# Ranking and scattering the tokens tile by tile during attention, with b_v folded into b_proj on the chip and V evicted by ScalarE

**Profile.** The page is one execution under the profiler, slowest core; times in us unless marked ns, Lnnn a source line. Parts: engine busy times, 40 slices in busy tenths (PEclk is TensorE's granted clock), DMA queues, the critical chain, the costliest instruction groups (busy, mean ns, idle before and its releaser), DMA issues.

```text
span 1294.1 us, 36289 instructions; the slowest of 8 cores (1253.5 to 1294.1 us)
## 1 busy us (share of the span) xinstructions
PE 1041.6 (80%) x11129; PEld 751.4 (58%) x11129; DVE 873.1 (67%) x1715; ACT 701.9 (54%) x1757; POOL 245.9 (19%) x286
## 2 busy tenths in 40 slices
PE   0487899899989987631579999999999999997661
PEld 0265565565656554421567777777777777777210
DVE  0037888888888888731137787777877777773584
ACT  0134454554555454400666666666666666665695
POOL 3010021111112111217100011111111100003365
PEclk9998999999999997675689999999999999999875
DMA  9990223133332128544476799999999988888523
GB/s 161 202 217 14 53 64 67 50 70 66 80 67 67 50 50 156 106 105 174 127 131 106 132 174 166 170 158 159 153 176 159 157 145 136 141 149 181 196 114 130
DMA packets 43976, 161.10 MB, mean 124 GB/s; under 512 B 9360, under 2 KB 10512, under 8 KB 35600
## 3 DMA queue, kind: packets, MB, share of 16 engines
q0 software_dynamic: 26560, 126.79, 54.2%
q1 hardware_dynamic: 17232, 32.01, 8.3%
HBM read 220.55 MB, written 27.13 MB: 191 GB/s over the span
## 4 chain that ended last, share of the span: by engine, by line
PE 55%; DVE 14%; issue 12%; DMA 7%; ACT 7%; another core or an unknown queue 2%; ACTq 2%; DVEq 1%; SPq 1%; POOL 1%; POOLq 0%
PE p L1005 23%; PE p L1026 15%; DVE nmax L610 3%; DMA ones<-ones_bf 3%; ACT junk L1115 3%; DVE p_s L606 2%; DVE probT L570 2%; PE p_misc L464 2%; PE p_misc L446 2%; PE p_av L423 2%; DVE xn L635 2%; PE p_pt L407 2%; PE p_f L353 1%; DMA xg<-xg_scratch 1%
## 5 line engine op out<-in xcount | busy, mean ns | idle before, releaser
L1087 ACT ACTIVATE ht<-p,b1t 128x128 f32 x736 | 269.2, 372 | 186.1 <-PE p L1005 142.5
L1178 DVE TENSOR_TENSOR y<-p,y 128x1024 f32<-128x1024 f32 x208 | 254.7, 1224 | 110.8 <-PE p L1026 106.7
L547 ACT ACTIVATE prob<-p_s,nmax 128x384 bf16<-128x384 f32 x256 | 146.4, 577 | 206.6 <-DVE nmax L610 206.6
L1026 PE MATMUL p<-wo,ht 128*128 128x512 bf16 x896 | 230.0, 379 | 3.1 <-ACT ht L1087 1.4
L1165 DVE COPY wcopy<-wring 128x1024 bf16 x368 | 139.1, 421 | 86.1 <-PE p L1005 71.8
L1005 PE MATMUL p<-xgT_a,wring 128*128 128x128 bf16 x2048 | 142.3, 221 | 20.8 <-ACT xgT_a L1108 16.6
L1005 PEld LDWEIGHTS p<-xgT_a,wring 128*128 128x128 bf16 x2048 | 127.9, 99 | 48.5 <-issue 22.1
L1005 PEld LDWEIGHTS p<-xgT_a,wcopy 128*128 128x128 bf16 x2048 | 122.0, 98 | 23.4 <-issue 3.2
L1005 PE MATMUL p<-xgT_a,wcopy 128*128 128x128 bf16 x2048 | 130.8, 219 | 2.8 <-issue 2.8
L610 DVE TENSOR_REDUCE nmax<-p_s 128x1 f32<-128x384 f32 x256 | 129.9, 548 | 0.1
L1005 PE MATMUL p<-xgT_b,wcopy 128*128 128x128 bf16 x1792 | 116.0, 224 | 6.5 <-issue 4.0
(11 more groups left out here) (144 smaller groups left out, 1366.5 us busy)
## 6 DMA issues: line engine op xcount, KB each, us to landing
wring<-w_steps POOLq DMA_DIRECT2D x64, 1024.0 KB
xn<-x_own SPq DMA_DIRECT2D x16, 512.0 KB, 3.6
xn<-beta POOLq DMA_DIRECT2D x16, 512.0 KB, 5.3
xe_scratch<-xn SPq DMA_DIRECT2D x16, 512.0 KB, 2.9
wo<-wo_pairs POOLq DMA_DIRECT2D x16, 512.0 KB, 19.1
xg_scratch<-x1b SPq DMA_DIRECT2D x23, 256.0 KB, 30.6
xg<-xg_scratch SPq DMA_DIRECT2D x23, 256.0 KB
xT<-x_t POOLq DMA_DIRECT2D x9, 512.0 KB, 8.9
```

Of the source, the lines that this page charges most:

```text
L547: e.activation(t_prob[:, p0:p0 + W3], p_s[m0][:, 0:W3], AF.Exp, bias=t_nmax[:, m0:m0 + 1], accum_out=t_den[:, d0:d0 + 1]).then_inc(s_ex, 1)
L1026: mm = e.matmul(p_y[u % 2][:, half * 512:(half + 1) * 512], piece(2 * g + i2, t), t_wo[:, c0:c0 + 512], start=(i2 == 0), stop=(i2 == 1))
L1087: e.activation(h_out, p_win(n), AF.Gelu, bias=b_in).then_inc(s_gel, 1)
L1178: e.tensor_tensor(y, p_y[u % 2], y, op=ALU.add).then_inc(s_ya, 1)
```

**Timings so far.**

| | before |
|---|---|
| time, median of 3 | 1294.12 us |
| the profiled execution: time | 1295.67 us |
| the profiled execution: span of its slowest core | 1294.1 us |
| spans of the 8 cores | 1253.5 to 1294.1 us |
| granted TensorE clock, mean of cores | 0.927 to 0.944 of full speed |
| PE busy | 1041.6 us (80%) |
| DVE busy | 873.1 us (67%) |
| ACT busy | 701.9 us (54%) |
| POOL busy | 245.9 us (19%) |
| chain that ended last | PE 55%, DVE 14%, issue 12%, DMA 7%, ACT 7% |
| HBM read, written | 220.55 MB, 27.13 MB |

**Computes.**

```python
def _L0_attn_ref(x, W_attn, b_attn, W_proj, b_proj):      # x: (2, 8192, 1024) f32, 16 heads of 64
    q, k, v = jnp.split(x @ W_attn + b_attn, 3, axis=-1)   # then split in heads
    scores = jnp.einsum('bhtd,bhsd->bhts', q, k) / 8
    # causal and local: j <= i and j >= i - 256
    attn = jax.nn.softmax(jnp.where(mask, scores, -jnp.inf), axis=-1)
    out = jnp.einsum('bhts,bhsd->bhtd', attn, v)           # then heads joined
    return out @ W_proj + b_proj

def _L0_ffn_ref(x, Wr, W1, b1, Wo, bo, gamma, beta):       # 8 experts, 1024 -> 4096 -> 1024
    expert_idx = jnp.argmax(jax.nn.softmax(x @ Wr.T, axis=-1), axis=-1)
    inter = 0
    for e in range(8):
        mask = (expert_idx == e)[:, None]
        inter = inter + mask * jax.nn.gelu(x @ W1[e] + b1[e], approximate=False)
    y = inter @ Wo + bo + x
    return layernorm(y, eps=1e-12) * gamma + beta

x = layernorm(x + _L0_attn_ref(...))
x = layernorm(x + _L0_ffn_ref(x, ...))
```

**Modification.**

- Each tile's tokens are ranked one pass later, beside attention. GpSimd makes the one-hot rows and their running sum, TensorE two matmuls of 8 columns into a spare corner of the bank of the transposed probabilities, VectorE reads the rank out. GpSimd works out the row, expert * 2048 + rank, and scatters the tile at once. Only the last tile is left for after attention.
- The windows are fetched by 23 indirect gathers from GpSimd (6 buffers instead of 4); a row of a slot that has no token comes from one block of 128 zero rows, so the 23 zero stores are gone. The scatters of the token numbers move behind the loads of steps 2 and 3.
- The table work after attention gives the gather's rows first. VectorE evicts every second transposed window and makes its weight copies of step 0 before and between them. ScalarE runs one Gelu on a single column ahead of the expert part.
- b_v is taken from V. It is split into two bf16 parts, multiplied with W_proj by 32 matmuls of 512 columns in the first tile, and added to the broadcast b_proj. ScalarE then evicts V with a plain copy.

```diff
 def attn_sync(e):
-        e.dma_start(t_bv[:], bcast_src(d_ba, 2048, C)).then_inc(q_setup, 16)
+        e.dma_start(t_bvc[:], bass.AP(d_ba.tensor, 2048, [[1, 128], [128, NKC]]),
+                    allow_slow_non_contiguous=True).then_inc(q_setup, 16)
...
-        e.wait_ge(s_zero, 1)
-        for j in range(NP):
-            e.dma_start(d_xg[j * 128:(j + 1) * 128, :], t_x1b[:, 15 * C:16 * C]
-                        ).then_inc(q_zero, 16)
+        e.dma_start(d_xg[ZROW:ZROW + 128, :], zero_rows).then_inc(q_zero, 16)
...
 def attn_gpsimd(e):
+            if t == 0:
+                e.wait_ge(s_bpv, 2)
...
+            if t >= 2:
+                attn_count(e, t - 2)
...
+                if t >= 2:
+                    attn_scatter(e, t - 2, xg_top)
...
+        attn_scatter(e, NTT - 1, xg_top)
+    def attn_scatter(e, u, xg_top):
+        e.wait_ge(s_rkr, u + 1)
+        e.tensor_scalar(t_slot[:, u:u + 1], t_idx[:, u:u + 1], float(EROWS),
+                        t_rank[:, u:u + 1], op0=ALU.mult, op1=ALU.add).then_inc(s_slot, 1)
+        e.wait_ge(s_slot, u + 1)
+        e.wait_ge(s_xc, u + 1)
+        e.indirect_dma_start(
+            d_xg, IndirectOffsetOnAxis(ap=t_slot[:, u:u + 1], axis=0),
+            t_x1b[:, (u % NX1) * C:(u % NX1 + 1) * C].bitcast(I32), None,
+            bounds_check=xg_top, oob_is_err=False).then_inc(q_sc[u % NX1], 16)
 def attn_tensor(e):
+                if i == 4 and t >= 2:
+                    attn_rank(e, t - 2)
...
+                if t == 0 and i in (2, 5):
+                    attn_bias_v(e, (i - 2) // 3)
+    def rank_mms(e, out, u):
+        e.matmul(out, t_ustr[:], t_oh[:, u * NE:(u + 1) * NE], start=True, stop=False)
+        e.matmul(out, t_ones[:], t_cum[:, u * NE:(u + 1) * NE],
+                 start=False, stop=True).then_inc(s_rkm, 1)
+    def attn_bias_v(e, half):
+        e.wait_ge(s_bv, 4)
+        e.wait_ge(q_wp[half], 32)
+        if half == 1:
+            e.wait_ge(s_bpv, 1)
+        for kc in range(2 * NKC):
+            w0 = half * 4096 + kc % NKC * 512
+            mm = e.matmul(p_misc[:], bvx[:, kc * 128:(kc + 1) * 128], t_wp[:, w0:w0 + 512],
+                          start=(kc == 0), stop=(kc == 2 * NKC - 1))
+        mm.then_inc(s_bvm, 1)
 def attn_vector(e):
+                if i == 4 and t >= 2:
+                    attn_rank_read(e, p_rk, t - 2)
...
-                if i in PROJ_AT and t < NTT - 2:
-                    f = 24 + 6 * t + PROJ_AT.index(i)
-                    if f % 12 >= 8:
-                        attn_keep_v(e, f)
 def attn_keep_v(e, f):
-        e.tensor_tensor(t_vring[:, v0:v0 + 512], f_bank(f)[:],
-                        t_bv[:, half * 512:(half + 1) * 512], op=ALU.add).then_inc(s_ve, 1)
+        e.copy(t_vring[:, v0:v0 + 512], f_bank(f)[:]).then_inc(s_ve, 1)
+    def attn_count(e, u):
+        e.wait_ge(s_arg, 4 * u + 4)
+        e.tensor_scalar(t_oh[:, u * NE:(u + 1) * NE], k_iota, t_idx[:, u:u + 1], None,
+                        op0=ALU.is_equal).then_inc(s_oh, 1)
+        e.wait_ge(s_oh, 2 * u + 2)
+        e.tensor_tensor(t_cum[:, (u + 1) * NE:(u + 2) * NE], t_cum[:, u * NE:(u + 1) * NE],
+                        t_oh[:, u * NE:(u + 1) * NE], op=ALU.add).then_inc(s_oh, 1)
 def ffn_gpsimd(e, xg_top):
-        for t in range(NTT):
+        e.wait_ge(q_zero, 16)
+        for i in range(NX1):
+            e.wait_ge(q_sc[i], 16 * (NTT // NX1))
+        for j in range(NP):
+            e.wait_ge(s_tb, TB_STAT if j < NE else TB_DYN)
+            if j >= NXG:
+                e.wait_ge(s_xt, j - NXG + 1)
             e.indirect_dma_start(
-                d_xg, IndirectOffsetOnAxis(ap=t_slotp[:, t:t + 1], axis=0),
-                t_x1b[:, t * C:(t + 1) * C], None,
-                bounds_check=slot_top, oob_is_err=False).then_inc(q_sc, 16)
+                t_xg[:, (j % NXG) * C:(j % NXG + 1) * C].bitcast(I32), None,
+                d_xg, IndirectOffsetOnAxis(ap=t_row[:, j:j + 1], axis=0),
+                bounds_check=xg_top, oob_is_err=True).then_inc(q_gx[j % NXG], 16)
...
         for s in range(2, NSTEP):
             w_next(e, s)
+            if s in (2, 3):
...
+                for t in range(8 * (s - 2), 8 * (s - 1)):
+                    e.indirect_dma_start(
+                        d_perm, IndirectOffsetOnAxis(ap=t_slotc[:, t:t + 1], axis=0),
+                        t_ids[:, t * 16:(t + 1) * 16], None,
+                        bounds_check=row_top, oob_is_err=False).then_inc(q_pm, 16)
 def ffn_evict(e, j):
         e.wait_ge(s_xt, j + 1)
-        e.copy(xg_tile(j), p_t[j % 4]).then_inc(s_xe, 1)
+        if j % 2 == 0:
+            e.copy(xg_tile(j), p_t[j % 4]).then_inc(s_xe[0], 1)
+        else:
+            e.tensor_copy(xg_tile(j), p_t[j % 4]).then_inc(s_xe[1], 1)
 def ffn_vector(e):
+        for d in range(NWC):
+            ffn_copy(e, 0, d, woff, addr)
+        ffn_evict(e, 1)
+        for k in range(NP):
+            if k % 2 == 1 and k + 2 < NP:
+                ffn_evict(e, k + 2)
+            d = NWC + k - NE - 1
+            if NWC <= d < NDYN:
+                ffn_copy(e, 0, d, woff, addr)
```

More of the change, by code:

```diff
@@ L36 @@
 PIECE = 2304
-NXG = 4
-NTAB = 38
+NXG = 6
+NX1 = 4
+EROWS = TCORE
+ZROW = NE * EROWS
+NTAB = 34
+TB_STAT = 15
+TB_DYN = 25
 NKC = 8
@@ L81, in build_program @@
         np.arange(NDYN), 128 * np.arange(NE), 128 * np.arange(NDYN),
-        2048 + 128 * (np.arange(NDYN) % 2)]).astype(np.float32)
+        2048 + 128 * (np.arange(NDYN) % 2), TCORE * np.arange(NE)]).astype(np.float32)
     tok_np = np.repeat(np.arange(TCORE).reshape(NTT, 128).T, 16, axis=1).astype(np.int32)
     tok_rows = nc.inline_tensor(np.ascontiguousarray(tok_np), "tok_rows").ap()
-    cst = nc.inline_tensor(np.tile(row_f32[None, :], (128, 1)), "cst_f32").ap()
+    lane = np.arange(128, dtype=np.float32)[:, None]
+    cst_np = np.concatenate([np.tile(row_f32[None, :], (128, 1)), lane], axis=1)
+    cst = nc.inline_tensor(np.ascontiguousarray(cst_np.astype(np.float32)), "cst_f32").ap()
+    zero_rows = nc.inline_tensor(np.zeros((128, C // 2), dtype=np.int32), "zero_rows").ap()
     ident_f32 = nc.inline_tensor(np.eye(128, dtype=np.float32), "ident_f32").ap()
@@ L116, in build_program @@
     k_pad = t_cst[:, 125:140]
+    k_e2048 = t_cst[:, 140:148]
+    k_lane = t_cst[:, 148:149]
     t_perm = at("perm", [128, NTT], I32)
@@ L126, in build_program @@
     t_masks = at("masks_sb", [128, 3 * W3], BF16)
-    t_bv = at("bv_bc", [128, C], F32)
+    t_bvc = at("bv_col", [128, NKC], F32)
+    t_bvh = at("bv_hi", [128, NKC], BF16)
+    t_bvl = at("bv_lo", [128, NKC], BF16)
     t_bp = at("bp_bc", [128, C], F32)
@@ L153, in build_program @@
     t_wp = at("wp", [128, 8192], BF16)
-    t_x1b = at("x1b", [128, NTT * C], BF16)
-    assert cursor[0] == 196608
+    t_x1b = at("x1b", [128, NX1 * C], BF16)
+    cursor[0] = 194560
+    t_oh = at("oh", [128, NTT * NE], BF16)
+    t_cum = at("cum", [128, (NTT + 1) * NE], BF16)
+    t_rank = at("rank", [128, NTT], F32)
+    t_slot = at("slot", [128, NTT], I32)
+    t_gj = at("table_junk", [128, 1], F32)
+    t_rj = at("rank_junk", [128, NE], F32)
+    assert cursor[0] <= 196608
     cursor[0] = RING
@@ L171, in build_program @@
     q_w = [sem(f"q_w{i}") for i in range(4)]
-    s_zero = sem("s_zero")
+    s_oh = sem("s_oh")
+    s_rkm = sem("s_rkm")
+    s_rkr = sem("s_rkr")
+    s_slot = sem("s_slot")
+    q_sc = [sem(f"q_sc{i}") for i in range(NX1)]
     s_eps = sem("s_eps")
     s_bqs = sem("s_bqs")
+    s_gt = sem("s_gt")
+    s_bv = sem("s_bv")
+    s_bvm = sem("s_bvm")
+    s_bpv = sem("s_bpv")
     s_fm = sem("s_fm")
@@ L402, in attn_prob_t @@
             e.wait_ge(s_pe, n)
+        if n >= 21 and n % 8 == 5:
+            e.wait_ge(s_rkr, n // 8 - 1)
         for h in range(2):
@@ L409, in attn_prob_t, with attn_rank, attn_rank_read @@
         mm.then_inc(s_pt, 1)
+    def attn_rank(e, u):
+        e.wait_ge(s_oh, 2 * u + 3)
+        e.wait_ge(s_pe, min(8 * (u + 2) + 4, NPAIR))
+        rank_mms(e, p_rk, u)
+    def rank_mms(e, out, u):
+        e.matmul(out, t_ustr[:], t_oh[:, u * NE:(u + 1) * NE], start=True, stop=False)
+        e.matmul(out, t_ones[:], t_cum[:, u * NE:(u + 1) * NE],
+                 start=False, stop=True).then_inc(s_rkm, 1)
+    def attn_rank_read(e, ranks, u):
+        e.wait_ge(s_rkm, u + 1)
+        e.scalar_tensor_tensor(t_rj[:], ranks, 1.0, t_oh[:, u * NE:(u + 1) * NE],
+                               op0=ALU.mult, op1=ALU.mult,
+                               accum_out=t_rank[:, u:u + 1]).then_inc(s_rkr, 1)
     def attn_weigh(e, n):
@@ L508, in attn_scalar @@
                         attn_keep_kq(e, f)
+                    else:
+                        attn_keep_v(e, f)
                 if t >= 1 and i == 3:
@@ L514, in attn_scalar @@
                                  scale=-0.5).then_inc(s_rs, 1)
+        e.wait_ge(s_eps, 2)
+        e.activation(t_gj[:], t_eps[:, 0:1], AF.Gelu).then_inc(s_gt, 1)
         ffn_scalar(e)
@@ L551, in attn_vector @@
     def attn_vector(e):
```

(102 more changed lines are left out.)

123 lines of the change are left out of this document (47 added, 76 removed).

**Forecast.** The prediction took the handover from attention to the experts, where nothing computes, as the largest thing acted on. From 1294 us it took 40 (handover), 5 (attention) and 3 (startup) and added 6 (b_v fold): 1252 us, range 1237 to 1270.

**After the run.** New time over old: 1.0098, so slower.

The changed kernel takes 1307.18 us (median of 7 runs, of which six lie between 1302.59 and 1309.46) against 1294.12 us before (7 runs, 1287.42 to 1297.28). The ratio is 1.0098, 95% interval 1.0077 to 1.0119: slower by 1%. The profiled execution took 1308.31 us.

The account below looks back on a forecast made before the run.

Parts of the forecast that it names:

- a handover 40 us shorter: From attention to the experts: ranking and scattering all tiles but the last beside attention gains 40 us, bounds 30 to 48.
- attention 5 shorter: Attention: VectorE loses 28 evictions, 19 us, but gets 14 rank reads; TensorE is busy 132.89 of 145.00 us, so 5 us.
- a start 3 shorter: Startup: 23 zero stores and one broadcast go, gaining 3 us.
- 6 for folding b_v: First tile: 32 matmuls of 512 columns cost 7.6 us, of which about 6 show.
- a delay of 5 us: Experts: loads of step 2 are issued only behind the last gather, so step 2 probably starts some 5 us late.
- the pace of the expert part's first step: Step 0 of the experts: 23 gathers at about 1.3 us take 30; step 0 ends near 616, step 1 near 627.
- The first gather: Handover, on GpSimd: the first of 23 indirect gathers is issued near 583.
- The last of the 23: Handover, on GpSimd: the last gather is issued near 613, at about 1.3 us a gather.
- The 16.76 us for which ScalarE stands: Handover before the change: ScalarE stands 16.76 us until 624.44, counted in the stretch where nothing computes.
- The way that was named for a slower kernel: Gathers and step 2 loads fill DMA queues: step 0 takes 60 us, not 30; attention slows 15; about 1297 us.
- The chance of 3% for slower: Whole kernel: 3% for slower by over 1%, beside 93% for faster by over 1% and 4% for within 1%.

**Why the prediction was wrong.**

It forecast 1252 us, the sum of a handover 40 us shorter, attention 5 shorter, a start 3 shorter and 6 for folding b_v. Measured were 1307.18 us, 13 us slower than before.

**The main cause.** The change does shorten what it is made for: from the last argmax to step 1 it is 53.2 us in place of 76.7 (mean of the cores), and attention's ordinary tiles are half a microsecond shorter. It is slower because it brings three waits with it, none of which the sum had. With all three taken away the kernel took 1273.76 us, 33.4 us less than the changed one and 0.9837 of before (0.9806 to 0.9867). They are:

- The start, forecast 3 us shorter, was 9.9 longer. The prediction counted the 23 zero stores and the broadcast of b_v as gone and put the new 4 KB load of b_v at nothing. It is 1024 pieces of 4 bytes, each of which took its turn with a piece of the weight loads, and landed 32.4 us after its issue; the 512 KB that it replaced had taken 14.6. With the same values read in 128 runs of 32 bytes, and nothing else changed, the kernel took 1295.43 us, 11.75 less.
- Attention, forecast about even, was 8.1 us longer. Two terms were off the other way: the tiles gained 6 us, as forecast or a little better, and the fold of b_v, priced at 6, stretched the passes of the first tile by only 2.5 us in sum (from 29.5 to 32.0). TensorE had gaps there, 6.8 us before and 4.7 after on the slowest cores, and was granted 0.95 of the full clock in place of 0.88. The missing term is a stop of 13 us in the thirteenth period. The counts for the ranks (0.31 and 0.20 us) are GpSimd's, behind an addition that waits 28 us for x while the first weight loads of the experts pass, and TensorE waits for the counts. With the counts moved ahead of that addition, and nothing else, the kernel took 1295.29 us, 11.89 less. The prediction priced the ranks as work of VectorE and TensorE and never asked whose order they stand in.
- Step 1 went from 12.2 to 27.5 us. The loads of bo and beta had moved behind the last transposes, and VectorE's weight copies of step 1 wait for them. The prediction named only a delay of 5 us, by the weight loads of step 2. With these two loads put back alone, step 1 took 13.1 us and the kernel 1302.24, 4.94 less, which by itself isn't clear of noise: steps 2 and 3 grew from 37.2 to 46.0 us, as the scatters of token numbers had been running under that wait.

**The handover's size.** Forecast were 40 us up to the beginning of step 2, and the stretch from the last argmax to step 1 gave 23.5 (mean of the cores). The step that failed is the pace of the expert part's first step. The first gather came as forecast, 9.3 us after the last argmax (forecast 10). The last of the 23 was forecast 30 us later and came 32.4 to 33.0 us later on cores 0 to 3 and 36.5 to 39.8 on cores 4 to 7, where engines stood in waits that the profile can't name. And step 1 was forecast to start 3 us after the last gather; it started 7.4 to 10.1 after it. It didn't help to start ScalarE sooner: with its register loads spread out, step 1 began 1.2 us earlier.

The 16.76 us for which ScalarE stands in the kernel before were read as a part of the handover. They fall beside the scatters of token numbers, and only one die has them (16.5 to 18.7 us on cores 0 to 3, none on cores 4 to 7). No run takes the scatters out of the kernel before. But the change only moves them, from in front of step 0 to beside steps 2 and 3, and waits of the same kind then stand there, on one die, and go when the scatters go. So the tacit step that all is as before from step 2 on failed as well. In the kernel without the three waits steps 2 and 3 took 44.4 us; with these scatters left out as well they took 35.1, and the kernel 1255.77 us. Before, they took 34.9.

**The other side.** The way that was named for a slower kernel, gathers and loads at twice the price, isn't what happened: step 0 took 30.1 us in the mean and 34.2 at most, not 60. The chance of 3% for slower came from asking only whether the priced terms might be larger, and not what else had changed place.

**What to carry to other kernels.**

When work moves to another engine or another place, write down for each new wait what stands ahead of it in the order of the engine that releases it, and when that is late at its worst. An operation of 0.2 us behind a 28 us wait costs what the wait is. Price a DMA by its pieces and by what runs beside it, not by its bytes. A load that is moved to a quiet place is free only if no later work stands behind it there.

**What the runs showed of the hardware.**

Tiny pieces take turns with large ones: 163 to 187 pieces of 4 bytes started in each 4 us, and as many of mostly 4096 bytes, so the 1024 values needed some 26 us and landed 32.4 us after their issue, while the same bytes in 128 runs landed 10.4 us after it.

Beside the indirect transfers of the handover and the first steps the engines of one die stand in waits whose releaser the profile can't name, and those of the other die don't. In the kernel before it was ScalarE on cores 0 to 3, for 16.5 to 18.7 us beside sixteen indirect scatters of 128 rows of 64 bytes (128 KB in all). With these scatters beside steps 2 and 3, and the three waits taken away, such waits of VectorE, ScalarE and GpSimd came to 30 to 37 us in steps 1 to 3 on each of cores 4 to 7 and to zero on cores 0 to 3. Without the scatters they were zero in these steps on all eight, but not beside the 23 gathers of 128 rows of 2 KB in step 0: there they came to 13 to 20 us on cores 0 to 3. The die was the same in the profiled executions of the four runs on one chip (cores 4 to 7) and of the two on another (cores 0 to 3).

On core 7 the same two steps took 51.9 us with the scatters and 35.6 without. What the engines lacked isn't settled. It isn't DMA bandwidth: on that core the DMA engines were near idle from 635 to 644 us (3% busy), while ScalarE stood still from 638.0 to 646.5. Nor did a transfer of instructions start between 634.5 and 658.3. What couples an indirect transfer to engines that don't wait for it, and why on one die, stays open.
